# Causal mask of one-head score tiles moved from TensorE to VectorE, maxima transposed in one piece, last key tile summed by matmuls

### What is the reference?

```python
q_blhd = jnp.einsum('bld,dhk->blhk', x_bld, Wq)
latent_bll = jnp.einsum('bld,dc->blc', x_bld, Wkv_down)
k_blhd = jnp.einsum('blc,chk->blhk', latent_bll, Wk_up)
v_blhd = jnp.einsum('blc,chk->blhk', latent_bll, Wv_up)
attn = jnp.einsum('bqhd,bkhd->bhqk', q_blhd, k_blhd) / jnp.sqrt(HD)
mask = (jnp.arange(l)[None, :] <= jnp.arange(l)[:, None])[None, None]
attn = jax.nn.softmax(jnp.where(mask, attn, neg_inf), axis=-1)
y_blhd = jnp.einsum('bhqk,bkhd->bqhd', attn, v_blhd)
return jnp.einsum('bqhd,hdo->bqo', y_blhd, Wout)
```

### Which lines change?

Half of the mask's matmuls go: a tile of one head is masked by VectorE, in one instruction that adds the mask, writes the tile back to PSUM and takes the minimum of the negated row. The four-head tile gets its mask by one wide matmul ahead of its scores. The maxima of a unit lie in one array of 32 columns, are transposed once, and go out in one DMA instead of two. The last key tile's probabilities are summed by four more matmuls of `den`, and VectorE's `add_last` goes. The stacking DMAs of a batch go in another order, after a wait for the low parts.

```diff
-                for row, part, ready, count in ((0, qhi, "qhi_ready", G * b + hi), (LD, qhi, "qhi_ready", G * b + hi),
-                                                (2 * LD, qlo, "misc_free", MISC[("q", (b, hi - 1))] + 1)):
-                    sp.wait_ge(s[ready], count)
-                    for i in range(HG):
-                        dst = q[row:row + LD, :, :].rearrange("p (g i) t -> p g i t", i=HG)[:, lo:hi, i, :]
+                sp.wait_ge(s["qhi_ready"], G * b + hi)
+                sp.wait_ge(s["misc_free"], MISC[("q", (b, hi - 1))] + 1)
+                for k in range(HG):
+                    for r, part in enumerate((qhi, qhi, qlo)):
+                        i = (k + r) % HG
+                        dst = q[r * LD:(r + 1) * LD, :, :].rearrange("p (g i) t -> p g i t", i=HG)[:, lo:hi, i, :]
                         sp.dma_start(dst.bitcast(F32), part[i * LD:(i + 1) * LD, lo:hi, :].bitcast(F32)
                                      ).then_inc(s[done], 16)
...
-                for r in range(2):
-                    sp.dma_start(qstack[b % 2][R3 + r:R3 + r + 1, g * HG:(g + 1) * HG, :].bitcast(F32),
-                                 max_rows[r * HG:(r + 1) * HG, u % 2, :].bitcast(F32)).then_inc(s[f"max_rows{u % 2}"], 16)
+                sp.dma_start(qstack[b % 2][R3:RM, g * HG:(g + 1) * HG, :].bitcast(F32),
+                             max_rows[:, u % 2, :].bitcast(F32)).then_inc(s[f"max_rows{u % 2}"], 16)
...
-                nc.vector.tensor_reduce(neg_max[:, u % 2, j, heads[0]:heads[0] + nh],
-                                        ps[:, score_bank(nn), 0:nh * w].rearrange("p (h n) -> p h n", h=nh), AX.X, ALU.max,
-                                        negate=True).then_inc(s["max_ready"], 1)
+                if nh == 1:
...
+                    sc = ps[:, score_bank(nn), 0:w]
+                    nc.vector.tensor_tensor_reduce(sc, sc, mask_add[:, L - w:L], -1.0, -2.0 * NEG, ALU.add, ALU.min,
+                                                   neg_max[:, u % 2, heads[0], j:j + 1]).then_inc(s["max_ready"], 1)
+                else:
+                    nc.vector.tensor_reduce(neg_max[:, u % 2, heads[0]:heads[0] + nh, j],
+                                            ps[:, score_bank(nn), 0:nh * w].rearrange("p (h n) -> p h n", h=nh), AX.X, ALU.max,
+                                            negate=True).then_inc(s["max_ready"], 1)
...
-            def add_last(u):
-
-                for pair in range(2):
-                    n = ITEMS * u + 6 + pair
-                    dve.wait_ge(s["probs_masked"], n + 1)
-                    dve.wait_ge(s["sums_added"], 4 * u + 3 + pair)
-                    total = prob_sums[:, u % 2, 2 * pair:2 * pair + 2, (TB - 1) * P:L]
-                    nc.vector.tensor_tensor(total, total, probT[:, n % PIECES, :, 0:P], ALU.add).then_inc(s["sums_ready"], 1)
...
-                    for j in range(TB):
-                        last = nc.tensor.transpose(pb[0:2 * HG, j * P:(j + 1) * P],
-                                                   max_parts[:, a % 2, j, :].bitcast(F32), ident[:, :])
+                    last = nc.tensor.transpose(pb[0:2 * MR, 0:P], max_parts[:, a % 2, :, :, :].rearrange(
+                        "p r h j -> p (r h j)").bitcast(F32), ident[:, :])
...
                     pe.wait_ge(s["sums_begun"], 2 * (a + 1))
-                    pe.wait_ge(s["sums_ready"], 2 * (a + 1))
+                    pe.wait_ge(s["sums_added"], 4 * (a + 1))
+                    pe.wait_ge(s["probs_masked"], ITEMS * (a + 1))
                     for j in range(TB):
                         for h in range(HG):
-                            last = nc.tensor.matmul(ps[h * LD:(h + 1) * LD, MISC_BANK, 0:P], to_rows[:, j, :],
-                                                    prob_sums[:, a % 2, h, j * P:(j + 1) * P], start=j == 0, stop=j == TB - 1)
+                            nc.tensor.matmul(ps[h * LD:(h + 1) * LD, MISC_BANK, 0:P], to_rows[:, j, :],
+                                             prob_sums[:, a % 2, h, j * P:(j + 1) * P], start=j == 0, stop=False)
+                    for h in range(HG):
+                        last = nc.tensor.matmul(ps[h * LD:(h + 1) * LD, MISC_BANK, 0:P], to_rows[:, TB - 1, :],
+                                                probT[:, (ITEMS * a + 6 + h // 2) % PIECES, h % 2, 0:P], start=False, stop=True)
...
+                bank = ps[:, score_bank(nn), :]
+                if j == 0:
+                    nc.tensor.matmul(bank, identb[:, :], mask_qk[:, :, :], start=True, stop=False)
                 for m, hh in enumerate(heads):
                     h = g * HG + hh
-                    nc.tensor.matmul(ps[:, score_bank(nn), m * w:(m + 1) * w], qstack[b % 2][0:R3, h, j * P:(j + 1) * P],
-                                     lstack[0:R3, b * L:b * L + w], start=True, stop=False)
-                    last = nc.tensor.matmul(ps[:, score_bank(nn), (m + 1) * w - P:(m + 1) * w], identb[:, :], mask_qk[:, :],
-                                            start=False, stop=True)
+                    last = nc.tensor.matmul(bank[:, m * w:(m + 1) * w], qstack[b % 2][0:R3, h, j * P:(j + 1) * P],
+                                            lstack[0:R3, b * L:b * L + w], start=j > 0, stop=j > 1 or j == 0 and m == HG - 1)
+                    if j == 1:
+                        last = nc.tensor.matmul(bank[:, (m + 1) * w - P:(m + 1) * w], identb[:, :], mask_qk[:, 0, :],
+                                                start=False, stop=True)
                 last.then_inc(s["scores_ready"], 1)
...
                 if t < NT:
                     pe.wait_ge(s["x2n_ready"], t + 1)
+                    if t == 0:
+                        pe.wait_ge(s["csetup_free"], len(csetup))
```

More of the change, by code:

```diff
@@ L69, in decoder_layer @@
         identb = sb("identb", [P, P], BF16)
-        mask_qk = sb("mask_qk", [P, P], BF16)
+        mask_qk = sb("mask_qk", [P, 4, P], BF16)
         early = sb("early", [P, 8 * L])
@@ L89, in decoder_layer @@
         c_V = sb("c_V", [P, B, KC, D])
+        mask_add = c_V[:, 0, 0:TB, :].rearrange("p c n -> p (c n)")
         w_r = sb("w_r", [P, E])
@@ L126, in decoder_layer @@
         qlo = sb("qlo", [P, G, L], F32R)
-        neg_max = sb("negm", [P, 2, TB, HG])
-        max_parts = sb("mparts", [P, 2, TB, 2 * HG], F32R)
-        max_rows = sb("mT", [2 * HG, 2, L], F32R)
+        neg_max = sb("negm", [P, 2, HG, TB])
+        max_parts = sb("mparts", [P, 2, 2, HG, TB], F32R)
+        MR = HG * TB
+        max_rows = sb("mT", [2 * MR, 2, P], F32R)
         PIECES = 6
@@ L143, in decoder_layer @@
                 "values_out0 values_out1 values_out2 values_out3 values_back slot_y_out0 slot_y_out1 slot_y_out2 slot_y_out3 y_out",
-                "pool_order consts slots_zeroed scattered0 scattered1",
+                "pool_order consts mask_ready slots_zeroed scattered0 scattered1",
                 "var_ready std_ready xn_ready x2_rstd_ready x2n_ready x3n_ready",
@@ L153, in decoder_layer @@
                 "scoresT_ready probs_ready probs_masked",
-                "sums_begun sums_added sums_ready",
+                "sums_begun sums_added",
                 "outputs_ready outputs_drained",
@@ L426, in _ @@
             pool.wait_ge(s["consts"], 2)
-            chain(nc.gpsimd.memset(mask_qk[:, :], 0.0))
-            nc.gpsimd.affine_select(out=mask_qk[:, :], in_=mask_qk[:, :], compare_op=ALU.is_ge, fill=NEG, base=0,
-                                    pattern=[[-1, P]], channel_multiplier=1).then_inc(s["consts"], 1)
+            chain(nc.gpsimd.memset(mask_qk[:, :, :], 0.0))
+            nc.gpsimd.affine_select(out=mask_qk[:, :, :], in_=mask_qk[:, :, :], compare_op=ALU.is_ge, fill=NEG, base=0,
+                                    pattern=[[0, HG], [-1, P]], channel_multiplier=1).then_inc(s["consts"], 1)
             pool.wait_ge(s["consts"], 3)
+            chain(nc.gpsimd.memset(mask_add, 0.0))
+            last = mask_add[:, L - P:L]
+            nc.gpsimd.affine_select(out=last, in_=last, compare_op=ALU.is_ge, fill=NEG, base=0,
+                                    pattern=[[-1, P]], channel_multiplier=1).then_inc(s["mask_ready"], 1)
             chain(nc.gpsimd.memset(lower[:, :, :], 1.0))
@@ L592, in misc @@
                     if a >= 2:
-                        act.wait_ge(s[f"max_rows{a % 2}"], 32 * (a // 2))
-                    nc.scalar.activation(max_rows[:, a % 2, :], pb[0:2 * HG, :], ACT.Copy).then_inc(s["misc_free"], 1)
+                        act.wait_ge(s[f"max_rows{a % 2}"], 16 * (a // 2))
+                    nc.scalar.activation(max_rows[:, a % 2, :], pb[0:2 * MR, 0:P], ACT.Copy).then_inc(s["misc_free"], 1)
             def yev(u):
@@ L623, in _ @@
                         else:
-                            act.wait_ge(s["sums_ready"], 2 * v + r - 5)
+                            act.wait_ge(s["misc_full"], MISC[("den", v)] + 1)
```

(19 more changed lines are left out.)

### What did one profiled run look like?

How to read it: one execution, slowest core, us unless ns; L and a number is a source line. 1 busy time by engine, 2 the same in 40 slices (tenths; PEclk the granted TensorE clock), 3 DMA queues, 4 the chain that set the end, 5 groups by cost and what they waited for, 6 DMA issues and landing times.

```text
span 542.0 us, 10800 instructions
## 1 busy us (share of the span) xinstructions
PE 476.2 (88%) x3758; PEld 361.0 (67%) x3758; DVE 347.1 (64%) x802; ACT 221.7 (41%) x420; POOL 263.6 (49%) x369
## 2 busy tenths in 40 slices
PE   5769995998989988999999986897686899999994
PEld 5346563665756666666766654776575899999864
DVE  6455473775667757477773537786955776677764
ACT  1504352553445524455562214545234344444350
POOL 8300561665457636477573614673275740172064
PEclk9955796999999999799996897898877999999998
DMA  8480083000920029001101480000011232243122
GB/s 312 147 174 1 2 164 72 2 2 3 182 53 3 3 48 189 2 4 31 55 3 39 132 347 22 1 1 1 0 41 58 90 108 69 70 123 95 40 82 75
DMA packets 34273, 38.57 MB, mean 71 GB/s; under 512 B 4428, under 2 KB 25708, under 8 KB 33708
## 3 DMA queue, kind: packets, MB, share of 16 engines
q1 hardware_dynamic: 31884, 30.66, 22.4%
q0 software_dynamic: 2336, 7.21, 3.8%
HBM read 14.57 MB, written 10.44 MB: 46 GB/s over the span
## 4 chain that ended last, share of the span: by engine, by line
PE 65%; DVE 12%; DMA 6%; SPq 5%; POOL 5%; issue 4%; ACT 2%; DVEq 0%; POOLq 0%
PE ps L1218 9%; PE ps L1197 8%; PE ps L1233 7%; PE ps L1406 7%; PE ps L1395 7%; SPq L329 4%; PE ps L1199 3%; DMA big<-mT 3%; PE ps L1164 3%; PE ps L1174 3%; PE ps L1151 3%; POOL probT L538 2%; PE ps L1169 2%; PE ps L1126 2%; PE ps L1344 2%
## 5 line engine op out<-in xcount | busy, mean ns | idle before, releaser
L771 DVE TENSOR_REDUCE negm<-ps 128x1 f32<-128x384 f32 (+3 forms) x176 | 106.3, 638 | 66.9 <-PE ps L1199 66.0
L625 ACT ACTIVATE probT<-ps 128x1024 f32<-128x1024 f32 (+3 forms) x128 | 87.9, 699 | 96.0 <-PE ps L1218 96.0
L491 POOL TENSOR_SCALAR_AFFINE_SELECT probT<-probT 128x256 f32<-128x256 f32 x128 | 53.5, 419 | 141.9 <-ACT probT L625 141.8
L1197 PE MATMUL ps<-lstack,big 96*128 96x128 f32 (+3 forms) x256 | 85.0, 407 | 6.4 <-DMA big<-qlo 6.4
L1218 PE MATMUL ps<-big,lstack 98*128 98x512 f32 (+3 forms) x256 | 79.0, 402 | 11.4 <-DMA big<-mT 10.6
L1218 PEld LDWEIGHTS ps<-big,lstack 98*128 98x128 f32 x256 | 44.3, 204 | 40.8 <-issue 24.3
L1197 PEld LDWEIGHTS ps<-lstack,big 96*128 96x128 f32 x256 | 56.4, 223 | 8.8 <-DMA big<-qlo 4.0
L538 POOL DMA_INDIRECT probT<-y_slots,posi x32 | 30.7, 960 | 64.9 <-DMA y_slots<-ystage 55.7
L1199 PE MATMUL ps<-mask_qk,identb 128*128 128x128 bf16 x256 | 61.9, 248 | 0.0
L477 POOL TENSOR_TENSOR early<-probT 128x768 f32<-128x768 f32 x32 | 58.2, 1819 | 0.0
L1395 PE MATMUL ps<-xslotT,f_upE 128*128 128x128 f32 x368 | 49.1, 277 | 2.4 <-DVE f_upE L1039 2.0
(11 more groups left out here) (163 smaller groups left out, 801.2 us busy)
## 6 DMA issues: line engine op xcount, KB each, us to landing
big<-qhi SPq DMA_DIRECT2D x24, 256.0 KB, 5.2
big<-qlo SPq DMA_DIRECT2D x12, 256.0 KB, 7.1
x_slots<-probT POOLq DMA_DIRECT2D x2, 1472.0 KB, 9.4
xg<-x_slots SPq DMA_DIRECT2D x46, 64.0 KB
y_slots<-ystage SPq DMA_DIRECT2D x46, 64.0 KB, 1.5
f_up<-in_wup SPq DMA_DIRECT2D x1, 2304.0 KB, 8.9
f_dn<-in_wdown SPq DMA_DIRECT2D x1, 2304.0 KB, 14.4
big<-qhi SPq DMA_DIRECT2D x8, 192.0 KB, 4.1
```

Source lines behind the costliest of these rows:

```text
L491: nc.gpsimd.affine_select(out=probT[:, n % PIECES, :, 0:P], in_=probT[:, n % PIECES, :, 0:P], compare_op=ALU.is_ge, fill=0.0, base=0, patt ...
L625: nc.scalar.activation(probT[:, n % PIECES, :, 0:w], ps[:, 2 + 2 * (n % 2):4 + 2 * (n % 2), 0:w], ACT.Exp).then_inc(s["probs_ready"], 1)
L771: nc.vector.tensor_reduce(neg_max[:, u % 2, j, heads[0]:heads[0] + nh], ps[:, score_bank(nn), 0:nh * w].rearrange("p (h n) -> p h n", h=nh ...
L1197: nc.tensor.matmul(ps[:, score_bank(nn), m * w:(m + 1) * w], qstack[b % 2][0:R3, h, j * P:(j + 1) * P], lstack[0:R3, b * L:b * L + w], sta ...
```

### What were the times without the change?

| | |
|---|---|
| device time, median of 3 runs | 535.38 us (535.38 to 538.37) |
| span of the profiled execution | 542.0 us |
| TensorE busy (PE) | 476.2 us, 88% |
| VectorE busy (DVE) | 347.1 us, 64% |
| ScalarE busy (ACT) | 221.7 us, 41% |
| GpSimd busy (POOL) | 263.6 us, 49% |
| mean granted TensorE clock | 0.909 of full speed |
| chain of waits, by engine | PE 65%, DVE 12%, DMA 6%, DMA issue by SyncE (SPq) 5%, POOL 5% |

### What did the forecast say?

TensorE was taken to set the pace of attention between batch boundaries, transfers at the boundaries. The terms -12 + 1 + 3 - 3 + 1 - 2 summed to -12 us, giving 523.5 us, range 511 to 536.

### Did it help?

Faster: a run takes 1.8% less time than it did.

The changed kernel takes 528.32 us (median of 20 executions; 524.89 to 535.90), the kernel before 537.30 us beside it. Five of the changed kernel's executions are slow ones, at 535.34 to 535.90 us, and the ratio is taken from the fast fifteen, whose median is 527.76 us. The ratio is 0.9823, 95% interval 0.9801 to 0.9845: 9.5 us faster (537.3 x 0.0177), with 8.3 to 10.7 us in the interval.

A forecast was written before the change was run, and what follows sets the result against it.

The forecast's parts named there:

- boundary terms: At the three batch boundaries: +3 us for time won and lost, -3 for one transfer less, -2 for mixed transfers.
- TensorE sets the pace between batch boundaries: Attention, 60 to 280 us, sixteen units of 12.4 us: work taken off TensorE counts almost fully, together -12 us.
- other masks: TensorE in attention: the 128 mask matmuls on one-head tiles go, 8.4 us, plus 3 us for their weight loads.
- transposes of the maxima: TensorE in attention: 3.1% of the chain of waits, 8.5 us; one piece for four saves 4 us.
- denominators: TensorE in attention: their matmuls hold 12.7 us for 256; 64 more cost 3 us.
- VectorE stays off the path: Attention units: fused instruction 50 to 80 ns above the reduction, near TensorE's pace in a unit's last three slots, +1 us.
- One transfer less: Batch boundaries: one transfer less to issue each of three times, -3 us.
- the new order of the transfers: Stacking of the next batch: mixing sources and destinations may speed the transfers, -2 us.
- the wait for the low parts: Stacking now waits for the low parts first: +1 us, at the start.
- Time won ahead of a boundary is lost there: Three waits for the maxima's transfer, 11.0 us in all, are set by transfers, so time won just ahead is lost: +3 us.
- One microsecond at the start: At the start, the stacking waits for the low parts first: +1 us.

### Why was the prediction right, and where its boundary terms were wrong?

The time was forecast at 523.5 us, 12 us faster, and measured at 528.3, 9.5 us faster (ratio 0.9823, 0.9801 to 0.9845), inside the range of 511 to 536.

**The main cause of the gain is that TensorE no longer applies the masks of one-head tiles.** With these masks alone put back on TensorE, and all else of the change kept, the kernel took 536.95 us against 537.15 us for the kernel before (ratio 1.0011, 0.9967 to 1.0056): no gain was left that could be told from the noise, and a unit of attention rose from 11.7 to 12.2 us.

**TensorE sets the pace between batch boundaries: right.** The forecast was 12 us over 16 units, 0.75 us a unit. A plain unit went from 12.43 to 11.69 us, 0.74. Taking the time from one group of matmuls' start to the next's in such a unit, before and after:

| TensorE, us in one plain unit | before | after | forecast for the difference |
|---|---|---|---|
| scores (after: with the four-head mask) | 3.42 | 3.63 | |
| other masks | 1.02 | 0.16 | -0.71 for both rows |
| transposes of the maxima | 0.35 | 0.04 | -0.25 |
| denominators | 0.99 | 1.20 | +0.19 |
| all else | 6.65 | 6.66 | 0 |
| sum | 12.43 | 11.69 | -0.77 |

The measured differences are -0.65, -0.31 and +0.21. The masks were priced 0.06 us too high and the transposes 0.06 too low, so the sum is closer than its terms. Of the masks' 0.71, 0.19 were for weight loads, a size that no row gave; by their share of the chain of waits alone they would have come to 0.53, and the measured 0.65 lies between. And only the units without other work are 0.74 us shorter. Those that also project the next batch's queries (units 4 and 8) are 0.57 and 0.56 shorter, and units 13 and 14 are 0.60 and 0.38 shorter.

**VectorE stays off the path: right, its price too high.** One microsecond was set aside for a fused instruction 50 to 80 ns above the plain reduction. The pass takes 714 ns against 687, and its readout 140 more, but the readout overlaps the next pass: back to back a 512-score tile comes every 0.65 us, where plain reductions back to back come every 0.67. From 160 to 190 us VectorE is busy 21.07 us, before 21.52, and from 60 to 290 us TensorE waited 5.0 us for VectorE's tiles, before 4.4, none of it at a score tile; only unit 0 began after a longer wait for the maxima, 1.69 us instead of 0.78. The Trainium skill (VectorE: DVE Perf Modes, Two Vector instructions with no wait between them) says that an operation which also writes out its accumulator is two instructions; the trace agrees, with a readout beside every fused pass.

**One transfer less and the new order of the transfers: they saved half of what was forecast, and the wait for the low parts took most of that back.** They were to give 3 and 2 us at the three boundaries; the 2 us for the order had no row behind them. The stacking's new wait for the low parts was priced at 1 us, at the start alone, but it also comes at each boundary. SyncE's issues at the second one, first of the kernel before, then after:

```profile
135.79 7.81 SPq L329 DMA_DIRECT2D big<-qhi  x8
143.65 4.31 SPq L329 DMA_DIRECT2D big<-qlo  x4
148.15 2.25 SPq L337 DMA_DIRECT2D big<-mT  x2
```

```profile
130.45 1.29 SPq L332 DMA_DIRECT2D big<-qhi  x2
...
142.74 0.65 SPq L339 DMA_DIRECT2D big<-mT  x1
```

From the first of these issues to the product that waits for the maxima it took 18.83, 18.37 and 18.40 us at the three boundaries before and 17.80, 17.69 and 17.56 after, 2.6 us less in all. Of this, 2.0 us lie behind the issue of the maxima's transfer, where there is one issue less; the twelve stacking issues in front of it take 12.4 to 12.5 us before and 12.2 to 12.3 after. But the first issue came within 0.1 us of the last high part before (135.70 and 135.79 us), and comes 0.8 us behind it now (129.64 and 130.45), when the low parts are written too: 2.2 us in all. No run takes the two savings apart.

**Time won ahead of a boundary is lost there: right, but larger than the 3 us set aside.** The unit ahead of the second boundary took 19.66 us before and 19.70 after, the one ahead of the third 19.68 and 19.56: TensorE arrived earlier and waited longer, 13.5 us in all for the maxima instead of 11.0. Behind the wait at the second boundary (2.94 us, before 2.15) the granted clock was 0.54 for ten microseconds, half the full 2.4 GHz for most of them, where it had stayed at 1.00, and the next unit took 15.66 us instead of 12.41. Over the six units around the boundaries the traces show 3.3 us more (-0.26 + 0.18 + 0.04 + 3.25 - 0.12 + 0.24) where 0.73 a unit would have been 4.4 us less: 7.7 us given back, 3.25 of them by that one fall of the clock, for which the forecast had no term. The Trainium skill (TensorE: Matmul & The Clock Gate, What's actually happening) says that the throttled state is the default and that activity releases it; the trace agrees, with 0.54 behind the wait and 1.00 over the ten microseconds after that (158 to 168 us).

That the waits are what holds these units up was shown by taking them away. With four of the twelve stacking transfers moved behind the maxima's, the changed kernel took 510.50 us (ratio to the kernel before 0.9534, 0.9470 to 0.9599); the units around the second boundary fell from 19.70 and 15.66 to 16.60 and 11.73 us, and the clock stayed at 1.00. The kernel before with the same edit took 523.31 us. With the wait out of the way, the change shortens the units ahead of the second and third boundaries by 0.71 and 0.74 us, as any plain one. The two gains as times, 9.5 us without the edit and 10.5 to 12.8 with it, are too close to tell apart; the unit lengths carry the point.

That the clock fell because the wait was longer is not shown. With the one-head masks back on TensorE the wait at the second boundary was 2.16 us, as in the kernel before, and the clock fell all the same (0.66 over ten microseconds, 15.31 us for the next unit); in the second trace of the kernel before a wait of 2.03 us left it at 1.00. So both traces of the kernel before kept the clock there and both kernels with the rest of the change lost it; whether that is another part of the change or chance stays open.

**One microsecond at the start: there, but not lasting.** The first score matmul came at 29.11 us instead of 27.54 (28.23 with the masks back on TensorE), as the transfers wait for the low parts; but unit 0 began at 47.32 instead of 47.58.

What stays open: the traces differ by 14.4 us, more than the timed 9.5. A stretch of half clock from 290 us on, 6.2 us of it, is in both traces of the kernel before and in that stage of none of the other kernels, also not where the code of the stage was the same. Unit 0 took 20.40 us before and 15.98 after, but 17.26 in the kernel before with the split transfers, and 16.21 with the masks back on TensorE. Those are differences of clock, and nothing here shows what brings them about. Without these two stretches 3.8 us of the 14.4 are left, so the one pair of traces does not add up to the timed gain: how far it comes from the 0.74 us a unit, and how far from stretches of clock that come and go between executions, is not known. The same holds for the run with the masks back, whose trace is only 4.1 us longer than that of the changed kernel (531.7 and 527.6), while its median is 8.6 us longer. That the time came out near the forecast is therefore in part luck: of its steps the 0.74 us a unit is confirmed, the sizes of the terms at the boundaries are not.

### What carries over to other kernels?

Price what leaves the busiest engine by its share of the chain of waits, stage by stage, with its weight loads; here the sum held to 0.03 us a unit and its terms to 0.06. Then look for stages whose length is set by transfers that start when the engine reaches a point: a faster engine gives its gain back there, and behind such a wait a stretch of half clock can follow, which cost 3.25 us here. A wait added in front of transfers has to be priced wherever it comes, not only at the start. A small transfer that the next step needs should not be issued behind a large one that is needed later; moving four of twelve transfers behind it was worth more here (17.8 us, 528.32 - 510.50) than the whole change.

### What was not expected of the hardware?

- The fused add and minimum over a PSUM tile, which also writes the tile back, is no slower back to back than a plain reduction: a tile of 512 scores every 0.65 us against 0.67.
- Twelve transfers of 256 KB between partitions were issued in 12.2 to 12.3 us with mixed sources and destinations and in 12.4 to 12.5 with four in a row to the same 32 partitions, and both moved about 178 GB/s (177 and 178 over 18 us).
- The length of a wait did not tell whether TensorE's clock fell behind it: waits of 2.03 and 2.15 us were followed by a granted clock of 1.00, one of 2.16 us by 0.66 over ten microseconds, and one of 1.20 us, at the first boundary of the kernel before with the split transfers, by 0.66 too.
